# Head attention of a graph block: two f16 parts in 48 rows, two heads side by side in the array, query halves as two streams, first pair projected into rows

**Profiler page.** One profiled execution on the slowest core, in us unless ns is written; L12 is line 12 of the kernel. 1 busy time (PEld: TensorE's weight loads), 2 busy tenths in 40 slices (PEclk: granted clock), 3 DMA queues, 4 the chain that ended last, 5 costly groups with the idle time before them and its releaser, 6 DMA issues.

```text
span 337.8 us, 4109 instructions; the slowest of 8 cores (333.9 to 337.8 us)
## 1 busy us (share of the span) xinstructions
PE 304.5 (90%) x1461; PEld 135.5 (40%) x1461; DVE 214.7 (64%) x449; ACT 155.1 (46%) x286; POOL 52.3 (15%) x32
## 2 busy tenths in 40 slices
PE   7698999969757499999999899999899999999995
PEld 2343444426411033323332333222464466644564
DVE  2854556367649848826884986432086877768762
ACT  1306334251700035576555655667314778246780
POOL 4106946098200000000000000000032000110000
PEclk9899999996967569999999999999999999999999
DMA  6988030300289500000000000000000000000000
GB/s 177 327 265 243 1 124 0 114 14 0 55 133 122 64 3 0 0 3 0 0 2 2 17 2 0 1 17 16 3 0 0 3 0 0 2 0 0 3 31 31
DMA packets 6099, 14.99 MB, mean 44 GB/s; under 512 B 1456, under 2 KB 1712, under 8 KB 6080
## 3 DMA queue, kind: packets, MB, share of 16 engines
q1 hardware_dynamic: 5984, 14.55, 17.8%
q0 software_dynamic: 96, 0.20, 0.2%
HBM read 10.63 MB, written 0.52 MB: 33 GB/s over the span
## 4 chain that ended last, share of the span: by engine, by line
PE 75%; DVE 10%; ACT 6%; issue 5%; DMA 2%; POOL 1%; SPq 0%; DVEq 0%; ACTq 0%
PE banks L1133 10%; PE banks L974 9%; PE banks L961 8%; PE banks L963 8%; PE banks L905 7%; PE banks L845 6%; PE banks L800 5%; PE banks L1040 3%; PE banks L834 3%; PE banks L1093 2%; PE banks L1043 2%; PE banks L855 2%; PE banks L857 2%; PE banks L856 2%; DVE xn L364 1%
## 5 line engine op out<-in xcount | busy, mean ns | idle before, releaser
L461 DVE CUSTOM_DVE_ANT_0 h_parts<-banks,noedge 128x1024 bf16<-128x1024 f32 x64 | 76.8, 1223 | 21.0 <-PE banks L905 18.6
L710 ACT ACTIVATE work<-banks 128x512 f32<-128x512 f32 x128 | 67.9, 601 | 46.7 <-PE banks L963 46.5
L905 PE MATMUL banks<-k_rows,q_rows 96*128 96x512 bf16 x128 | 43.2, 436 | 9.0 <-DMA k_rows<-kp 5.8
L961 PE MATMUL banks<-noedge_t,identb_s 128*128 128x512 bf16 x128 | 49.0, 383 | 1.1 <-ACT work L710 1.1
L963 PE MATMUL banks<-q_rows,k_rows 99*128 99x512 bf16 x128 | 48.8, 382 | 0.0
L280 POOL TENSOR_TENSOR rstd<-var,minus_half 128x4 f32<-128x4 f32 x8 | 8.1, 1017 | 201.9 <-DVE var L358 201.9
L294 POOL TENSOR_SCALAR noedge_t<-stage 128x1024 bf16<-128x1024 int32 x8 | 29.7, 3715 | 35.0 <-DMA stage<-in_adj_t 34.6
L1133 PE MATMUL banks<-wh,work 128*128 128x129 f32 x256 | 35.0, 285 | 0.0
L974 PE MATMUL banks<-work,vp 128*32 128x512 f32 x256 | 33.8, 605 | 0.0
L1133 PEld LDWEIGHTS banks<-wh,work 128*128 128x128 f32 x256 | 30.4, 191 | 5.3 <-issue 3.6
L565 DVE SCALAR_TENSOR_TENSOR work<-banks,fcol,work 128x512 f32<-128x512 f32 x32 | 23.2, 746 | 10.5 <-PE banks L1040 10.4
(11 more groups left out here) (146 smaller groups left out, 340.1 us busy)
## 6 DMA issues: line engine op xcount, KB each, us to landing
stage<-in_adj SPq DMA_DIRECT2D x8, 512.0 KB, 11.8
stage<-in_adj_t SPq DMA_DIRECT2D x8, 512.0 KB, 5.3
q_rows<-qp SPq DMA_DIRECT2D x6, 192.0 KB, 6.5
k_rows<-kp SPq DMA_DIRECT2D x6, 192.0 KB, 12.4
late_s<-in_late_pack SPq DMA_DIRECT2D x1, 898.0 KB, 15.6
gru_s<-in_gru_pack SPq DMA_DIRECT2D x1, 643.0 KB, 7.5
xs<-in_x SPq DMA_DIRECT2D x1, 512.0 KB, 4.8
out<-stage SPq DMA_DIRECT2D x2, 256.0 KB, 2.1
```

The costliest lines, as they stand in the source:

```text
L461: v.tensor_tensor_reduce(junk[:, n % 2, :], two_banks(bank), noedge[:, t, :], 1.0, LOWEST, ALU.add, ALU.max, rowmax[:, hp, a * T + t:a * T ...
L710: a.activation(work[:, n % PROBS, :], psum[:, 4 + n % 3, :], ACT.Exp).then_inc(S["prob_ready"], 1)
L905: last = mm(psum[:, bank + h, :], q_rows[0:ROWS, 2 * hp + a, t * P:(t + 1) * P], k_rows[0:ROWS, 2 * hp + a, halves[h]], start=True, stop=True)
L961: mm(psum[:, 4 + n % 3, :], identb_s[:], noedge_t[:, kt, (j % 2) * HALF:(j % 2 + 1) * HALF], start=True, stop=False)
```

**Old kernel.**

| | before |
|---|---|
| time, median of 3 runs | 341.43 us (340.42 to 341.61) |
| the profiled execution's own time | 339.73 us |
| its span, slowest core | 337.8 us (cores: 333.9 to 337.8) |
| TensorE matmul busy | 304.5 us, 90% |
| VectorE busy | 214.7 us, 64% |
| ScalarE busy | 155.1 us, 46% |
| chain that ended last | TensorE 75%, VectorE 10%, ScalarE 6%, issue 5%, DMA 2% |

**Task.**

```python
h = jnp.maximum(_layernorm(x, axis=-1), 0.0)
q = (h @ Wq).reshape(b, n, 8, 16).transpose(0, 2, 1, 3)      # k, v alike
scores = jnp.einsum('bhqd,bhkd->bhqk', q, k) / jnp.sqrt(jnp.float32(16))
scores = jnp.where(adj[:, None] > 0, scores, jnp.float32(-1000000000.0))
w = jax.nn.softmax(scores, axis=-1)
ctx = jnp.einsum('bhqk,bhkd->bhqd', w, v)
x = x + ctx.transpose(0, 2, 1, 3).reshape(b, n, 128) @ Wo + bo
```

**Patch.**

- A query or key is cut into two f16 parts, and three products of parts fill 48 rows. The two heads of a pair lie in rows 0 to 63 and 64 to 127 of one tile. The maxima have two f16 parts (units of 64, and the rest), in two rows behind the 48.
- A unit of work is a pair and a query half. The two halves run as two streams, the second four key tiles behind the first: 36 steps in place of 32, of which the first four and the last four hold two score tiles and not four. A step has two turns; in a turn, the two halves of a first-pass tile of one head are issued alternately with two scores of the other head.
- Only the 8 first-pass tiles of the first unit, and 3 of the next, come before the scores. Each unit has its own maxima and its own transfer of them.
- The rows of the first pair are made by projecting with weights repeated for the 48 rows (`FIRST_ROWS`), with no DMA; the other pairs still go by DMA.
- The weights of queries and keys are scaled by a norm on the chip, and the exponential undoes it (`shrink`). Sixteen matmuls count each query's absent edges (`lone`) in place of 14 that computed nothing; three parts of the sum of the values are added for queries with no edge.

```diff
-Q_BLOCKS = (0, 0, 1, 0, 2, 1)
-K_BLOCKS = (0, 1, 0, 2, 0, 1)
+PARTS = 3
+Q_BLOCKS = (0, 0, 1)
+K_BLOCKS = (1, 0, 0)
 ROWS = HD * len(Q_BLOCKS)
-PARTS = 3
+TOPS = 2
+GROUP = P // 2
...
+LAG = T // 2
+UNIT_STEPS = T * PAIRS + LAG
+AHEAD = 3
...
-WARM_START, WARM_QKV, WARM_SCORES, WARM_NORM, WARM_HALF = 21, 14, 8, 20, 10
+WARM_START, WARM_SCORES, WARM_NORM, WARM_HALF = 21, 8, 20, 10
...
-        def row_uses(hp):
-            return [("row", hp, t, a) for t in range(T) for a in range(2)] + [("max", hp)]
...
+        def row_uses(unit):
+            hp, half = divmod(unit, 2)
+            return [("row", unit, hp, half * TH + i, a) for i in range(TH) for a in range(2)]
+        lead_uses = row_uses(0) + [("max", 0)] + row_uses(1)[:AHEAD]
+        step_uses = row_uses(1)[AHEAD:]
+        for unit in range(2, UNITS):
+            rows = row_uses(unit)
+            step_uses += rows[:1] + [("max", unit - 1)] + rows[1:]
+        step_uses += [("max", UNITS - 1)] + [("sum", hp) for hp in range(PAIRS - 1)]
+        slot_order = lead_uses + step_uses + [("sum", PAIRS - 1), ("wo",)]
...
         def slot_bank(n):
-            return 2 * (n % 4) if n < 2 * T else 2 * (n % 2)
+            return 2 * (n % 2)
...
+        def streams(step):
+            at = [(half, *divmod(step - half * LAG, T)) for half in range(2)]
+            return [(half, hp, kt) for half, hp, kt in at if step >= half * LAG and hp < PAIRS]
+        jobs = [(step, half, hp, kt, a) for step in range(UNIT_STEPS) for a in (0, 1) for half, hp, kt in streams(step)]
+        first_job = [sum(1 for j in jobs if j[0] < step) for step in range(UNIT_STEPS + 1)]
...
+        FIRST_ROWS = ((0, 0, 0), (1, 0, 2), (1, 1, 1), (0, 1, 3))
...
-            rows_of(sp, FIRST_PAIR, 0, range(PARTS), "rows0_in")
-            rows_of(sp, FIRST_PAIR, 1, range(1, PARTS), "rows0_in")
-            for keys in range(2):
-                rows_of(sp, OTHER_PAIRS, keys, range(PARTS), "rows_in")
...
+            def maxima_in(unit):
+                hp, half = divmod(unit, 2)
+                sp.wait_ge(S["maxrow_ready"], unit + 1)
+                for a in range(2):
+                    row = a * GROUP + ROWS
+                    sp.dma_start(q_rows[row:row + TOPS, hp, halves[half]],
+                                 maxrow[a * TOPS * TH:(a + 1) * TOPS * TH, unit % 2, :]).then_inc(max_in[unit], 16)
+            for p in range(2):
+                for keys in range(2):
+                    rows_of(sp, keys, p)
+            maxima_in(0)
+            sp.wait_ge(S["vsum_cut"], PARTS + 1)
+            sp.dma_start(vsum_rows[:, :, :], vparts[:, :, :, :]).then_inc(S["vsum_in"], 16)
+            for unit in range(1, UNITS):
+                maxima_in(unit)
...
+            for i, (keys, h, bank) in enumerate(FIRST_ROWS):
+                dve.wait_ge(S["first_hi_ready"], i + 1)
+                v.scalar_tensor_tensor(out=(q_rows, k_rows)[keys][:, 0, halves[h]], in0=first_hi[:, i, :], scalar=(qmask_s, kmask_s)[keys],
+                                       in1=psum[:, bank, :], op0=ALU.mult, op1=ALU.add).then_inc(S["rows0_ready"], 1)
...
+            def cut_maxima(unit):
+                hp, half = divmod(unit, 2)
+                tops = rowmax[:, hp, :].rearrange("p (a t) -> p a t", a=2)[:, :, half * TH:(half + 1) * TH]
+                rest = maxrest[:, unit % 2, :].rearrange("p (a t) -> p a t", a=2)
+                parts = maxpart[:, unit % 2, :].rearrange("p (a c t) -> p a c t", a=2, c=TOPS)
+                dve.wait_ge(S["slot_free"], slot_at[("row", unit, hp, half * TH + TH - 1, 1)] + 1)
+                link(v.tensor_scalar(rest, tops, LOW_TOP, None, ALU.max))
+                link(v.tensor_scalar(parts[:, :, 0, :], rest, 1.0 / TOP_UNIT, None, ALU.mult))
+                v.scalar_tensor_tensor(out=parts[:, :, 1, :], in0=parts[:, :, 0, :], scalar=-TOP_UNIT, in1=rest,
+                                       op0=ALU.mult, op1=ALU.add).then_inc(S["maxpart_ready"], 1)
...
+                if use == ("max", 0):
+                    cut_maxima(0)
+                    dve.wait_ge(S["product_ready"], 1)
+                    v.reciprocal(shrink[:], product[:]).then_inc(S["shrink_ready"], 1)
...
+            act.wait_ge(S["grow_ready"], 1)
+            for keys in range(2):
+                a.activation(w_rows[keys], w_rows[keys], ACT.Copy, scale=grow[:, keys:keys + 1]).then_inc(S["weights_grown"], 1)
+            act.wait_ge(filled_s, FILLS)
+            for h in range(2):
+                act.wait_ge(S["lone_psum"], h + 1)
+                a.activation(lone[:, halves[h]], psum[0:PARTS, 4 + h, :], ACT.Relu, scale=1.0 / NO_EDGE, bias=all_but_one[:]
+                             ).then_inc(S["lone_ready"], 1)
...
+            for p in range(2):
+                for keys in range(2):
+                    for h in range(2):
+                        part(keys, h, p)
...
+            act.wait_ge(S["vsum_psum"], 1)
+            a.copy(vsum[:], psum[0:1, 6, 0:D].rearrange("p (h d) -> p h d", h=HEADS)).then_inc(S["vsum_saved"], 1)
+            def save(unit):
+                hp, half = divmod(unit, 2)
+                rows = slice(half * GROUP, (half + 1) * GROUP)
+                act.wait_ge(S["pv_done"], hp * T + half * LAG + T)
+                a.copy(pvs[rows, hp, :], psum[rows, 7, :]).then_inc(S["pair_saved"], 1)
...
+            act.wait_ge(S["shrink_ready"], 1)
+            for n, (step, half, hp, kt, _) in enumerate(jobs):
+                act.wait_ge(S["score_ready"], n + 1)
+                if n >= PROBS:
+                    act.wait_ge(S["pv_done"], jobs[n - PROBS][0] + 1)
+                a.activation(work[:, n % PROBS, :], psum[:, 4 + n % 3, :], ACT.Exp, scale=shrink[:]).then_inc(S["prob_ready"], 1)
...
-            keep_warm(WARM_QKV, 2)
+            pe.wait_ge(S["sumsq_saved"], 1)
+            pe.wait_ge(S["rT_ready"], 2 * LAYERS)
+            pe.wait_ge(noedge_t_ready, T)
+            for h in range(2):
+                for t in range(T):
+                    last = mm(psum[0:PARTS, 4 + h, :], ones_b[:], noedge_t[:, t, halves[h]], start=(t == 0), stop=(t == T - 1))
+                last.then_inc(S["lone_psum"], 1)
             turn_out(1)
...
+            def row_half(use, h):
+                _, unit, hp, t, a = use
+                rows = slice(a * GROUP, a * GROUP + ROWS)
+                return mm(psum[:, slot_bank(slot_at[use]) + h, :], q_rows[rows, hp, t * P:(t + 1) * P],
+                          k_rows[rows, hp, halves[h]], start=True, stop=True)
...
+            def mask(n):
+                _, half, hp, kt, a = jobs[n]
+                if n >= 3:
+                    pe.wait_ge(S["prob_ready"], n - 2)
+                mm(psum[:, 4 + n % 3, :], identb_s[:], noedge_t[:, kt, halves[half]], start=True, stop=False)
+            def score(n):
+                _, half, hp, kt, a = jobs[n]
+                rows = slice(a * GROUP, a * GROUP + ROWS + TOPS)
+                mm(psum[:, 4 + n % 3, :], k_rows[rows, hp, kt * P:(kt + 1) * P], q_rows[rows, hp, halves[half]],
+                   start=False, stop=True).then_inc(S["score_ready"], 1)
+            def context(step):
+                pe.wait_ge(S["prob_ready"], first_job[step + 1])
+                if step == 0:
+                    pe.wait_ge(S["vsum_in"], 16)
+                ns = range(first_job[step], first_job[step + 1])
+                for n in ns:
+                    _, half, hp, kt, a = jobs[n]
+                    if kt == 0:
+                        if hp:
+                            pe.wait_ge(S["pair_saved"], 2 * hp + half - 1)
+                        j = 2 * half + a
+                        mm(psum[SLOT * j:SLOT * (j + 1), 7, :], vsum_rows[:, 2 * hp + a, :], lone[:, halves[half]], start=True, stop=False)
+                for n in ns:
+                    _, half, hp, kt, a = jobs[n]
+                    j = 2 * half + a
+                    last = mm(psum[SLOT * j:SLOT * (j + 1), 7, :], vp[:, kt, 2 * hp + a, :], work[:, n % PROBS, :],
+                              start=False, stop=(kt == T - 1))
                 last.then_inc(S["pv_done"], 1)
...
-            for b, w in enumerate((wq_s, wk_s)):
+            pe.wait_ge(S["weights_grown"], 2)
+            for i, (keys, h, bank) in enumerate(FIRST_ROWS):
+                pe.wait_ge(S["hT_ready"], 2 + h + 1)
+                mm(psum[:, bank, :], w_rows[keys][:, 0:P], hT[:, halves[h]], start=True, stop=True).then_inc(S["first_ready"], 1)
...
+            for keys in range(2):
...
+                    mm(psum[0:REST, 4 + 2 * keys + h, :], w_rows[keys][:, P:P + REST], hT[:, halves[h]], start=True, stop=False,
+                       skip_group_check=True).then_inc(S["proj_ready"], 1)
...
+                pe.wait_ge(S["part1_ready"], 2 * keys + h + 1)
+                mm(psum[0:REST, 4 + 2 * keys + h, :], minus_ident[0:REST, 0:REST], (qp, kp)[keys][0:REST, 0, halves[h]],
+                   start=False, stop=True, skip_group_check=True).then_inc(S["rest_ready"], 1)
...
```

(168 more changed lines are left out.)

219 lines of the change are left out of this document (98 added, 121 removed).

**After the run.** Run time went up by 2.6%.

| | before | after |
|---|---|---|
| time, median | 341.43 us (340.42 to 341.61, 3 runs) | 350.12 us (349.21 to 350.47, 4 runs) |
| ratio | | 1.0259, 95% interval 1.0225 to 1.0293 |
| span, slowest core | 337.8 us | 347.4 us (cores: 344.3 to 347.4) |
| last gate matmul of the GRU, median of 8 cores | 71.0 us | 73.4 us |
| first tile of the first pass | 95.2 us | 93.5 us |

The stages are medians over the traces of the 8 cores. Runs that came out 4 to 6% longer than the others of the same kernel (one each of the kernel before, of both variants at once and of the fills later) belong to a slower state of the chip and are left out of the medians and ratios. The steps start 6.0 us earlier and take 15.3 us longer; the rest of the kernel is about as long as it was. That is the whole difference of some 9 us.

A forecast was written before the change was run, and what follows sets the result against it. Before the scores a chain of projection, DMA wait and VectorE tiles was taken to bound the kernel, afterwards a full TensorE. An earlier start (16 us) plus the steps (8 us) gave 24 us, so 317 us, range 304 to 332.

The forecast's parts named there:

- the sum for the steps: From first mask to last context: half-tile saving less extra steps, lone-query products and maxima transfers, net gain 7 to 8 us.
- 0.22 us per half tile disappears: In the steps on TensorE: if two heads really run side by side, 46 tiles save about 20 us.
- Some 13 us for four more steps, products for lone queries and seven transfers of maxima: In the steps: extra steps, lone-query products and half-empty steps cost some 6 us, seven later maxima transfers 1 us each.
- The scores start about 16 us earlier: Before the scores: an earlier first tile and fewer tiles on VectorE together start the scores about 16 us earlier.
- The first tile was put 6 us earlier: Before the scores: without DMA, 3.70 us of projection and 1.5 us of copies put it near 90.5, 6 us earlier.
- eight tiles in place of sixteen: Before the scores: eight first-pass tiles instead of sixteen save 9.8 us on VectorE.
- The strongest way to the other side: In the steps: row groups do not overlap, each maxima transfer stalls its stream 2 to 3 us; about 344 us; slower 0.06.

**Why the prediction was wrong.**

The prediction said 317 us, 24 us faster: 16 us from an earlier start of the scores and 8 us in the steps (in a step the second pass takes one key tile, with first-pass tiles beside it). The changed kernel took 350.1 us, some 9 us more than before. Of the 33 us between, 23 us lie in the steps and 10 us before them.

**The main cause: in the steps, a wait for the exponential and changes of array shape took back what two heads side by side gave.** From the first mask to the last context the changed kernel takes 133.0 us, the one before 117.7 us. Side by side itself works: with the tile and the score of a turn put in the same 64 rows, one after the other, the steps took 146.1 us, 13.1 us more. With exponentials of 128 in place of 512 columns, which nearly removes the wait, they took 124.2 us, 8.8 us less. The changes of shape go when the masks stand in 64 rows too. In the 21 full steps with tiles, which ran at a granted clock of 1.00 in all these runs, the changed kernel took 79.3 us; short exponentials took 6.6 us off (some 1.4 us of it in another wait for ScalarE, at changes of unit), masks in 64 rows 3.9 us and both together 10.6 us, so these are two costs that add up. With both, all steps took 118.5 us and the kernel 336.1 us, a ratio to before of 0.9846 against 1.0259. Both variants leave out work that the result needs: they price the wait and the changes, and are no kernels to use.

**The step that failed: the sum for the steps has no term for a wait and none for a change of shape.** It took off 20 us for the half tiles (the matmuls of 512 columns that make up a first-pass tile), added 13 us for more steps, products for lone queries and transfers of maxima, and put a step at about 2.9 us. The streams of such a step, a context of 1.00 us and eight slots of 0.22 us, add up to 2.76 us. The 21 full steps with tiles took 3.77 us on average; a plain one, without a transfer of maxima or a change of unit, took 3.57 us. Two things were put at nothing:

- *The wait.* A score is a mask and a product in one of three banks, and a bank is free once ScalarE has read it. Before, each score followed its own mask and the first exponential started 0.64 us after the step's first mask; four scores fitted into 2.85 us with the context. To put tiles beside scores, the change issues two masks first and both scores late (the first exponential starts 0.97 us after the first mask), and only one mask is left to do while the first exponential runs: the fourth mask stands 0.43 us in every plain step. With exponentials of 128 columns a plain step took 3.25 us. An order or a fourth bank that avoids the wait was not tried.
- *The changes of shape.* Matmuls over 128 rows start 0.22 us apart, and so do those over 64 rows; where one kind follows the other, the distance grows to about 0.32 us. The masks use all 128 rows and tiles and scores 64, so a plain step has three such changes that the kernel before did not have. Two of them lie on its path, the third within the wait: with masks in 64 rows a plain step took 3.35 us, with short exponentials as well 3.03 us. The Trainium skill, "TensorEngine Tiling (Array Packing)", Key Properties, says that a change of the tiling mode drains TensorE. The trace agrees, with 0.10 us for each.

Even with both removed the steps stayed some 9 us above the 110 us that were forecast. Part of that are the changes of unit and the last transfer of maxima, told below. Part is a fall of the granted clock late in the steps, which the changed kernel did not have (118.5 us as the median, 116.4 us on the two cores where it did not fall). The rest was not traced.

**"0.22 us per half tile disappears", about 20 us: two thirds of it.** Side by side was worth 13.1 us of the steps. Four half tiles in a step are 0.88 us, and a plain step became 0.64 us shorter than with the two heads one after the other (3.57 against 4.21 us). The array runs both at once, as the prediction has it. The rest falls into the wait: one after the other, the fourth mask waits 0.19 us, side by side 0.43 us.

**Some 13 us for four more steps, products for lone queries and seven transfers of maxima: the transfers were put too high.** They stood in the sum at 1 us each. The 21 full steps with tiles exceed 21 x 3.57 us by 4.3 us. Of that, five transfers of maxima take 0.15 us each. The other 3.5 us lie in the six steps at a change of unit: there two products for lone queries take 0.3 us, and TensorE waits up to some 0.4 us until ScalarE has saved the result of the unit before. Only the last transfer is dear: its step took 6.33 us, 2.8 us too long, with TensorE idle for 2.02 us for the last maxima. The extra steps were not measured alone.

**"The scores start about 16 us earlier": it was 6.0 us.** The first tile was put 6 us earlier and came 1.7 us earlier, in the medians of the cores. New fills on GpSimd slowed VectorE's first norm, and the GRU ended 2.4 us later; with the fills moved it ended 0.9 us earlier than before, the first tile came 5.2 us earlier than before, the scores 9.4 us earlier, and the kernel took 346.7 us, 2.8 us less by the ratios. The rows of the first pair were in place 5.1 us after the projection began, as forecast (5.2 us), but the first tile came only after 7.0 us, since the projections of the other pairs were issued ahead of it. Then eight tiles in place of sixteen should have saved 9.8 us and saved about 4: the values were multiplied out ahead of the eighth tile, at a mean granted clock of 0.66 from 100 to 120 us (a mix of the levels 2.4 and 1.2 GHz), with VectorE idle for 3.27 us. That the last two were a matter of issue order is read from the trace; it was not tried.

**The strongest way to the other side was named wrongly.** It asked for row groups that do not overlap and for a stall of 2 to 3 us at each transfer, and gave 344 us. The row groups overlap, five of the transfers cost 0.15 us each, and the kernel is slower all the same.

**What to carry to other kernels.**

When work is folded into an engine that is full, write down the order of the new step with every buffer's release, not the sum of its streams: a gain of 0.22 us per matmul is lost if the new order leaves nothing to do while the other engine frees the one bank that is missing. Count how often the shape of the array changes in the loop. When variants are compared, take a stretch that ran at the same granted clock in all of them: over all steps a constant scale of the exponential seemed to give 0.8 us, and in the 21 steps at clock 1.00 it gave 1.9 us. And small fills on an idle engine are not free if VectorE is on the path beside them.

**What the hardware showed that was not expected.**

- A change between matmuls over 128 and over 64 rows of the array costs 0.10 us. In the last steps of the changed kernel mask and score alternate singly, and start 0.32 us apart instead of 0.22 us (238.68, 239.00, 239.32 and 239.64 us).
- A scale read from a column in memory makes back-to-back exponentials of 512 columns take 0.63 us each, a constant 0.54 us.
- After TensorE had waited for the last maxima, its granted clock fell on some cores and not on others: with masks in 64 rows on six of eight (0.83 from 200 to 220 us on the slowest, after 1.85 us of waiting), with the constant scale on all eight, in the changed kernel, after 2.02 us, on none.
- Two scalings on VectorE took 2.02 us while GpSimd filled tiles, most of them of one or two partitions, and 0.75 us without. The Trainium skill, "SBUF — State Buffer", Who interferes with whom, tells of a pair of ports that GpSimd shares with VectorE's two-port modes, and that whoever issues second is blocked for the whole instruction; the trace agrees in that VectorE was slowed, and in that moving the fills gave 2.14 us for the norm in place of 3.16 us. That it was these ports no run here shows.
